# A two-layer graph kernel: more node rows held on chip, means folded into the centring, dense rows centred and summed on ScalarE

**Profile.** How to read it: one execution, slowest core, us unless ns; L and a number is a source line. 1 busy time by engine, 2 the same in 40 slices (tenths; PEclk the granted TensorE clock), 3 DMA queues, 4 the chain that set the end, 5 groups by cost and what they waited for, 6 DMA issues and landing times.

```text
span 1636.4 us, 20388 instructions
## 1 busy us (share of the span) xinstructions
PE 1094.1 (67%) x5054; PEld 796.5 (49%) x5054; DVE 1357.8 (83%) x4378; ACT 608.8 (37%) x1423; POOL 1066.2 (65%) x808
## 2 busy tenths in 40 slices
PE   4888888898898898700067777777777777780000
PEld 2666666666676667500045555555555555550000
DVE  6989999999999999600599999999999999973666
ACT  2545455444444444300144444444444444440000
POOL 6656578787766555666458888888888888862000
PEclk8656666666666666555566666666666666675555
DMA  7999976666666666322556666666666666636999
GB/s 237 318 313 315 320 200 156 149 149 148 158 140 147 142 142 152 61 10 10 165 162 160 156 159 161 156 161 164 155 164 159 160 162 157 159 52 212 414 414 378
DMA packets 165337, 298.63 MB, mean 182 GB/s; under 512 B 75034, under 2 KB 91627, under 8 KB 164324
## 3 DMA queue, kind: packets, MB, share of 16 engines
q1 hardware_dynamic: 89172, 253.42, 45.8%
q0 software_dynamic: 68992, 24.64, 17.5%
q10 hardware_dynamic: 7056, 19.27, 2.9%
HBM read 209.28 MB, written 127.50 MB: 206 GB/s over the span
## 4 chain that ended last, share of the span: by engine, by line
POOL 22%; DVE 20%; DMA 18%; issue 15%; PE 9%; ACT 1%; SPq 0%; POOLq 0%; ACTq 0%; DVEq 0%
POOL agg L454 14%; DMA kept_out<-x_mid 7%; PE ps_s L549 4%; POOL agg L497 3%; POOL nodes L413 3%; DVE same L824 3%; DMA agg<-y,once 2%; DMA agg<-ysq,once 2%; DVE ynrm L1037 2%; DVE x L1042 2%; PE ps_k L623 2%; POOL t L487 2%; DMA agg<-u,once 2%; DMA agg<-ynrm,once 2%; DVE ygam L1039 2%
## 5 line engine op out<-in xcount | busy, mean ns | idle before, releaser
L497 POOL DMA_INDIRECT agg<-sums,once x196 | 336.4, 1716 | 76.9 <-issue 57.7
L549 PEld LDWEIGHTS ps_s<-msg,same 128*128 128x128 f32 x1816 | 357.1, 302 | 33.5 <-issue 31.2
L549 PE MATMUL ps_s<-msg,same 128*128 128x48 f32 (+1 forms) x1816 | 361.9, 381 | 3.2 <-DVE msg L932 2.2
L413 POOL DMA_INDIRECT nodes<-in_table,dst_all x196 | 200.3, 1022 | 105.4 <-issue 52.5
L487 POOL DMA_INDIRECT t<-agg,src_all x196 | 211.1, 1077 | 84.3 <-issue 55.8
L623 PE MATMUL ps_k<-h_t,rw_sb 56*128 56x256 f32 x588 | 116.2, 508 | 152.9 <-issue 93.6
L623 PEld LDWEIGHTS ps_k<-h_t,rw_sb 56*128 56x128 f32 x588 | 59.1, 229 | 187.1 <-issue 108.2
L535 PE MATMUL ps_k<-types_lo,low_hot 128*128 128x392 bf16 x196 | 94.9, 484 | 66.6 <-DVE low_hot L798 46.3
L636 PE MATMUL ps_m<-hid,rw_sb 128*64 128x256 f32 x588 | 135.3, 630 | 0.0
L804 DVE SCALAR_TENSOR_TENSOR t<-iota_hi,hi_all,ps_k 128x392 f32<-128x392 f32 x196 | 113.8, 617 | 1.9 <-PE ps_k L536 1.5
L604 PE MATMUL ps_t<-ident,h 128*128 128x128 f32 x98 | 26.3, 359 | 129.7 <-DVE h L1031 124.3
(11 more groups left out here) (155 smaller groups left out, 2684.7 us busy)
## 6 DMA issues: line engine op xcount, KB each, us to landing
agg<-in_both SPq DMA_DIRECT2D x14, 2758.0 KB
t<-agg SPq DMA_DIRECT2D x49, 784.0 KB
kept<-kept_out SPq DMA_DIRECT2D x49, 404.0 KB
kept_in<-kept SPq DMA_DIRECT2D x49, 404.0 KB
agg<-bias_rows SPq DMA_DIRECT2D x49, 384.0 KB
x_mid<-x SPq DMA_DIRECT2D x49, 384.0 KB
rows<-in_src_rows SPq DMA_DIRECT2D x49, 256.0 KB
rows<-in_dst_rows SPq DMA_DIRECT2D x49, 256.0 KB
```

The lines of the kernel that those rows point to most:

```text
L413: pool.indirect_dma_start(nodes[s][:, t, :], None, table, bass.IndirectOffsetOnAxis(ap=dst_all[:, c:c + 1], axis=0)).then_inc(nodes_in[b % ...
L497: pool.indirect_dma_start(agg1, bass.IndirectOffsetOnAxis(ap=once1[b % LAG1][:, t:t + 1], axis=0), sums1[b % LAG1][:, t, :], None, compute ...
L549: last = mm(ps_s[:, t * width:(t + 1) * width], kept_same[:, at:at + P], m[:, v, :], start=(v == t), stop=(v == a + w - 1))
```

**Starting point.**

| | before |
|---|---|
| median of 3 runs | 1632.94 us (1632.65 to 1640.82) |
| profiled execution | 1638.52 us, span 1636.4 us |
| busy over the span | DVE 83%, PE 67%, POOL 65%, ACT 37% |
| stage one, 400 to 500 us | DVE 96.30, PE 90.49, ACT 48.82, POOL 70.55 us of 100 |
| 700 to 760 us | PE, DVE and ACT 0; POOL 38.15 us of 60 |
| stage two, 900 to 1100 us | DVE 185.81, PE 151.14, ACT 85.87, POOL 164.01 us of 200, in 119 POOL instructions |
| granted TensorE clock, mean | 0.614 of full speed |

**Reference program.**

```python
h = maximum(_layernorm(x, axis=-1), 0.0)
# layer 0: (src, dst), edge_attr, distances, node types and weights
gate = silu(edge_attr @ W1.T + b1) @ W2.T + b2
gate = gate + sum(emb[atom_z[src]] * (emb[atom_z[dst]] @ adaptW.T), axis=-1, keepdims=True)
msg = gate * h[dst] * (cw * mj)[:, None]
agg = segment_sum(msg, src) / clip(segment_sum(mj, src), 1e-8, None)[:, None]
x = x + (layernorm(h + agg) * gamma + beta)
# layer 1
h = maximum(_layernorm(x, axis=-1), 0.0)
h1 = relu(einsum('ni,rij->nrj', h, weight1) + bias1)
msg = einsum('nrj,rjo->nro', h1, weight2)[src, rel_type] * norm
x = x + relu(segment_sum(msg, dst) + bias2)
```

**Change tried.**

`AHEAD`, the ring of gathered blocks, grows from 24 to 34, and the gathers that run beside the adds are two tiles behind each block's four adds, in place of two tiles behind each pair of adds in the first blocks. All blocks sum over four tiles (`window0` gave pairs of tiles in the first ones). The x of the last 34 chunks stays in SBUF (`x_res`), so that its store to `x_mid` and its load in stage three fall away; tiles of stage one and of the later stages share the space. A mean of its own (a `tensor_scalar` by -1/48) is folded into the centring instruction (`scalar_tensor_tensor`) in both stages. The eight dense rows are no longer centred on VectorE: ScalarE takes each row with its mean as bias, in eight Square and eight ReLU instructions of 48 elements, each also summing its row (`accum_out`). `kept_out` has three slots in place of two, and `var` and its scaling are dropped.

```diff
-AHEAD = 24
+AHEAD = 34
 ARRIVE = 8
 LAG = 18
+KSLOTS = 3
 LAG1 = 4
 AHEAD1 = 6
-FIRST = 3
+FIRST = 4
+BEHIND = 2
...
-def window0(b):
-    return 2 if b < NBLOCK - PRERUN else TILES
-
-
-def window1(b):
-    return TILES
-
-
-def place(t, w):
-    return sum(P * (u % w + 1) for u in range(t))
-
-
-WIN = max(place(TILES, 2), place(TILES, TILES))
+def place(t):
+    return sum(P * (u + 1) for u in range(t))
+
+
+WIN = place(TILES)
...
+        x_res = sb("x_res", [P, RES * NR + TILES, H])
+
+        def x_rows(b):
+            if b < NBLOCK - RES:
+                return x2[b % 2][:, :, :]
+            at = (NBLOCK - 1 - b) * NR
+            return x_res[:, at:at + G, :]
...
-        x_last = [v[:, 0:PC] for v in (kept_out[0], kept_out[1], xt[0], xt[1])]
+        x_last = [v[:, 0:PC] for v in (kept_in[0], kept_in[1], kept_in[2], ygam[:, :, :].rearrange("p r h -> p (r h)"))]
         x_beta = [v[:, 0:NR, :] for v in x2]
-        out_sb = [v[:, :, :].rearrange("p r h -> p (r h)") for v in (rl[0], rl[1], sqd[0], sqd[1])]
+        out_sb = [t2[k // 2][:, :, :].rearrange("p r w -> p (r w)")[:, k % 2 * PC:(k % 2 + 1) * PC] for k in range(SLOTS)]
...
-                sp.dma_start(x_mid[b], x2[b % 2][:, TILES:G, :].rearrange("p r w -> p (r w)")).then_inc(x_stored[b % 2], 16)
+                if b < NBLOCK - RES:
+                    sp.dma_start(x_mid[b], x2[b % 2][:, TILES:G, :].rearrange("p r w -> p (r w)")).then_inc(x_stored[b % 2], 16)
                 if b + T2S < NBLOCK:
                     load_chunk(b + T2S)
-            sp.wait_ge(x_stored[0], 16 * uses(NBLOCK - 1, 2))
-            sp.wait_ge(x_stored[1], 16 * uses(NBLOCK - 2, 2))
+            for p in range(2):
+                sp.wait_ge(x_stored[p], 16 * ((NBLOCK - RES - 1 - p) // 2 + 1))
+
+            def load_mid(b):
+                if b < NBLOCK - RES:
+                    sp.dma_start(x_last[b % SLOTS][:, :], x_mid[b]).then_inc(last_in[b % SLOTS], 16)
+
+            for b in range(SLOTS):
+                load_mid(b)
             sp.wait_ge(S["added1"], 16 * COLS)
             for b in range(NBLOCK):
                 s = b % SLOTS
                 need(sp, S["out_done"], b - SLOTS + 1)
                 sp.dma_start(agg_last[s][:, :], agg1_chunks[b]).then_inc(last_in[s], 16)
-                sp.dma_start(x_last[s][:, :], x_mid[b]).then_inc(last_in[s], 16)
+                if b >= SLOTS:
+                    load_mid(b)
...
-                more = b + PRERUN
-                add0(b, 0)
-                add0(b, 1)
-                if more < NBLOCK:
-                    need(pool, S["hdst_done"], more - AHEAD + 1)
-                    need(pool, S["weight_done"], more - AHEAD + 1)
-                    gather_tile(more, 0)
-                    gather_tile(more, 1)
-                add0(b, 2)
-                add0(b, 3)
-                if more < NBLOCK:
-                    gather_tile(more, 2)
-                    gather_tile(more, 3)
+                for t in range(TILES):
+                    add0(b, t)
+                for c in range(PRERUN * TILES + BEHIND * b, PRERUN * TILES + BEHIND * (b + 1)):
+                    if c < COLS:
+                        if c % TILES == 0:
+                            room(c // TILES)
+                        gather_tile(c // TILES, c % TILES)
...
-                act.wait_ge(S["dc_done"], c + 1)
-                A(sqd[s][:, HR:NR, :], dc[:, :, :], ACT.Square).then_inc(S["sqd_done"], 1)
-                A(rl[s][:, HR:NR, :], dc[:, :, :], ACT.Relu).then_inc(S["rl_done"], 1)
+                act.wait_ge(S["dmean_done"], c + 1)
+                need(act, kept_stored[c % KSLOTS], 16 * (c // KSLOTS))
+                var_at = PC + G + TILES
+                for r in range(HR, NR):
+                    row = xn[s][:, (r - HR) * H:(r - HR + 1) * H]
+                    last = A(sqd[s][:, r, :], row, ACT.Square, bias=dmean[:, r - HR:r - HR + 1], scale=1.0,
+                             accum_out=kept_out[c % KSLOTS][:, var_at + r:var_at + r + 1])
+                last.then_inc(S["sqd_done"], 1)
+                for r in range(HR, NR):
+                    row = xn[s][:, (r - HR) * H:(r - HR + 1) * H]
+                    last = A(rl[s][:, r, :], row, ACT.Relu, bias=dmean[:, r - HR:r - HR + 1], scale=1.0,
+                             accum_out=rsum[s][:, r:r + 1])
+                last.then_inc(S["rl_done"], 1)
...
-                need(act, kept_stored[b % 2], 16 * (b // 2))
-                A(kept_out[b % 2][:, PC:PC + G], var[:, :], ACT.Sqrt, bias=eps[:, :], scale=1.0 / H).then_inc(S["std_done"], 1)
+                act.wait_ge(S["sqd_done"], b + 1)
+                need(act, kept_stored[b % KSLOTS], 16 * (b // KSLOTS))
+                A(kept_out[b % KSLOTS][:, PC:PC + G], kept_out[b % KSLOTS][:, PC + G:KEPT], ACT.Sqrt, bias=eps[:, :], scale=1.0 / H).then_inc(S["std_done"], 1)
...
             def dense_mean(c):
                 dve.wait_ge(S["dsum_done"], c + 1)
+                need(dve, S["rl_done"], c)
                 V.tensor_scalar(dmean[:, :], dsum[:, :], -1.0 / H, None, ALU.mult).then_inc(S["dmean_done"], 1)
-
-            def dense_centre(c):
-                dve.wait_ge(S["dmean_done"], c + 1)
-                need(dve, S["rl_done"], c)
-                need(dve, S["sqd_done"], c)
-                V.tensor_tensor(dc[:, :, :], xn[c % 2][:, :].rearrange("p (r f) -> p r f", f=H), cols(dmean[:, :], H),
-                                ALU.add).then_inc(S["dc_done"], 1)
 
             dense_sum(0)
             dense_mean(0)
-            dense_centre(0)
...
-                same_up_to(b, window0(b), src_all, ahead, 0, 2)
+                same_up_to(b, src_all, ahead, 0, 2)
+                same_up_to(b, src_all, ahead, 2, 3)
                 dve.wait_ge(S["xsum_done"], b + 1)
-                V.tensor_scalar(xmean[:, :], xsum[:, :], -1.0 / H, None, ALU.mult).then_inc(S["xmean_done"], 1)
-                same_up_to(b, window0(b), src_all, ahead, 2, 3)
-                dve.wait_ge(S["xmean_done"], b + 1)
                 need(dve, S["ecsq_done"], b)
-                V.tensor_tensor(ec[:, :, :], node[:, :, 0:H], cols(xmean[:, :], H), ALU.add).then_inc(S["ec_done"], 1)
-                same_up_to(b, window0(b), src_all, ahead, 3, 4).then_inc(S["same_done"], 1)
+                V.scalar_tensor_tensor(out=ec[:, :, :], in0=cols(xsum[:, :], H), scalar=-1.0 / H, in1=node[:, :, 0:H], op0=ALU.mult,
+                                       op1=ALU.add).then_inc(S["ec_done"], 1)
+                same_up_to(b, src_all, ahead, 3, 4).then_inc(S["same_done"], 1)
                 if b + 1 < NBLOCK:
                     dense_sum(b + 1)
                 dve.wait_ge(S["sqd_done"], b + 1)
-                need(dve, S["std_done"], b)
-                V.tensor_reduce(var[:, TILES:G], sqd[s][:, :, :], AX_X, ALU.add).then_inc(S["var_d_done"], 1)
+                keep = kept_out[b % KSLOTS]
+                need(dve, kept_stored[b % KSLOTS], 16 * (b // KSLOTS))
+                V.tensor_reduce(keep[:, PC + G + TILES:PC + G + TILES + HR], sqd[s][:, 0:HR, :], AX_X, ALU.add).then_inc(S["var_d_done"], 1)
                 dve.wait_ge(S["ecsq_done"], b + 1)
-                V.tensor_reduce(var[:, 0:TILES], ecsq[:, :, :], AX_X, ALU.add).then_inc(S["var_e_done"], 1)
+                V.tensor_reduce(keep[:, PC + G:PC + G + TILES], ecsq[:, :, :], AX_X, ALU.add).then_inc(S["var_e_done"], 1)
                 dve.wait_ge(S["same_done"], b + 1)
                 V.scalar_tensor_tensor(out=turned[:, :], in0=ahead[:, :], scalar=1.0, in1=turn0_all[:, at:at + TILES], op0=ALU.is_gt,
                                        op1=ALU.mult).then_inc(S["turned_done"], 1)
                 V.tensor_tensor(coef[:, :], node[:, :, H:H + 1].rearrange("p t o -> p (t o)"), cw_all[:, at:at + TILES],
                                 ALU.mult).then_inc(S["coef_done"], 1)
                 dve.wait_ge(S["rl_done"], b + 1)
-                V.tensor_reduce(rsum[:, :], rl[s][:, :, :], AX_X, ALU.add).then_inc(S["rsum_done"], 1)
-                dve.wait_ge(S["var_d_done"], b + 1)
-                dve.wait_ge(S["var_e_done"], b + 1)
-                need(dve, kept_stored[s], 16 * (b // 2))
+                V.tensor_reduce(rsum[s][:, 0:HR], rl[s][:, 0:HR, :], AX_X, ALU.add).then_inc(S["rsum_done"], 1)
                 if b + 1 < NBLOCK:
                     dense_mean(b + 1)
-                V.tensor_scalar(kept_out[s][:, PC + G:KEPT], var[:, :], EPS / H, EPS * EPS, ALU.mult, ALU.add).then_inc(S["es_done"], 1)
                 dve.wait_ge(S["turned_done"], b + 1)
                 need(dve, S["added0"], 16 * TILES * (b - LAG + 1))
                 V.tensor_tensor(once[b % LAG][:, :], key_all[:, at:at + TILES], turned[:, :], ALU.add).then_inc(S["once_done"], 1)
-                dve.wait_ge(S["rsum_done"], b + 1)
-                V.tensor_scalar(rmean[:, :], rsum[:, :], -1.0 / H, None, ALU.mult).then_inc(S["rmean_done"], 1)
                 if b + 1 < NBLOCK:
                     type_of(b + 1, 0)
```

(82 more changed lines are left out.)

178 lines of the change are left out of this document (79 added, 99 removed).

**Estimate beforehand.** The prediction took GpSimd's adds to bound stage one, GpSimd's issue stage two and the DMA engines stage three: 1633 - 22 - 2 - 32 = 1577 us, range 1548 to 1632.

**After the run.** Run time went down by 2.2%.

The changed kernel took 1595.12 us (median of 4 runs, 1592.45 to 1599.56) against 1633.03 us (1632.65 to 1640.82): a ratio of 0.9777, 95% interval 0.9755 to 0.9798. The profiled execution of the changed kernel has a span of 1591.2 us, 45.2 us less than the 1636.4 us of before.

| stretch | before, us | after, us | difference |
|---|---|---|---|
| start to first gather of stage two (end of stage one) | 781.9 | 784.1 | +2.2 |
| first gather to last add of stage two | 705.4 | 693.2 | -12.2 |
| last add to end (stage three) | 149.1 | 113.9 | -35.2 |

A forecast was written before the change was run, and what follows sets the result against it.

The forecast's parts named there:

- Stage one: Up to the first gather of stage two: GpSimd's adds set the end, near 760 instead of 782 us, 20 to 25 us less.
- Stage three: After the last add: DMA engines 98% busy; 34 of 49 chunks move two units instead of three, about 32 us less.
- Stage two: GpSimd's issue of 119 instructions, busy 164 of 200 us, sets the time; VectorE's savings are worth 2 us.
- The cost of one short instruction with its sum: ScalarE in stage one: 0.3 us each, so 4.8 us a block for sixteen, against about 0.8 for two long ones.
- The block period: Stage one's loop through ScalarE, VectorE and TensorE: about 14 to 14.7 us a block, with some 4 us of slack estimated.
- The gain from one wait a block: GpSimd's adds in blocks 0 to 17: about 11.2 instead of 13.6 us a block, 43 us less, some given back.
- The rival named in the prediction: Stage one: short instructions cost 0.4 us or more, loop 16.5 us, end near 850, kernel about 1665 us; chance of slower 0.12.
- the main line: Stage one: faster adds outweigh blocks of about 14 to 14.7 us; adds end near 760 us, 20 to 25 us less.

**Why the prediction was right in sign and the saving smaller than forecast.**

**The main cause.** The kernel is faster, 1595.12 against 1633.03 us, because stage three moves less data: with x of 34 chunks kept in SBUF it takes 113.9 us from the last add to the end, against 149.1. With no chunk kept it took 146.4 us again, and the kernel was no faster than before (1641.37 us, ratio 1.0005). Stage one, the larger hope, ended where it had been, at 784.1 against 781.9 us, because two of its changes cancel. The mark of the first gather of stage two shows both, in six kernels:

| first gather of stage two, us | dense rows on VectorE | row by row on ScalarE | on ScalarE, third slot for their loads |
|---|---|---|---|
| adds of the first blocks in pairs, two waits a block | 781.9 (before) | 839.7 | 787.7 |
| one wait a block, two gathers behind the adds | 743.6 | 784.1 (after) | 763.0 |

Down the left column, one wait a block gives 38 us; along the bottom, the dense rows on ScalarE take 40.5 us away. The lower kernels also have the folded means and the other parts of the change, but these hardly move the mark: the changed kernel with its first adds in pairs again reached it at 840.5 us, against 839.7 us in the upper row. With the dense rows back on VectorE and all else changed, the kernel took 1562.91 us.

**Stage three: right.** The prediction took 34 of 49 chunks moving two units of data in place of three, out of a stage bound by its DMA engines, for 32 us. Measured were 35.2 us between the two profiles, and 32.5 us when the held x alone was taken out. Over all profiles stage three took 113.9 to 114.6 us in the four kernels that hold x, and 148.8 to 149.2 us in the three built on the kernel before.

**Stage two: right in kind.** It said that GpSimd's issue bounds the stage, so that VectorE's savings are worth 2 us. Between 900 and 1300 us GpSimd waited 2.1 us for another engine or a landing in the kernel before and 5.2 us after; the rest was its own work and the distance between its instructions. The two profiles differ by 12.2 us there, but over eight profiles the stretch is 700.7 us on average with the folded means and 703.8 without, so the 2 us can be neither confirmed nor denied. A single pair of profiles would have told a wrong story here.

**Stage one: the term that failed.** The prediction gave 20 to 25 us less, and 2.2 us more was measured. It gave 43 us for one wait a block and took some 20 back, because adds can't pass the blocks that feed them. That path took almost nothing: from 240 us to the end of stage one GpSimd waited 1.2 us for a block's indices or messages, and 90 us for landed adds. What took the gain back was the late first add and the slower landings. This miss of some 24 us is more than the 18 us between the forecast 1577 and the measured 1595 us; the other two stages gave more than forecast in the two profiles. Its parts:

- The cost of one short instruction with its sum, estimated at 0.3 us, measured 0.32 us, of which about 0.10 us is an instruction of its own that reads the sum. The block period, forecast at 14 to 14.7 us, measured 14.6. The Trainium skill, page "ScalarE: Activation LUTs", section "What ACT_TABLE_LOAD costs", gives about 280 ns + 0.833 ns an element for an instruction with a bias taken from a tile, and an overlap of about 93 ns between two in a row. For 48 elements an estimate from these figures is 320 ns. The trace agrees: 325 to 327 ns busy, and the next instruction starts 0.22 us after it, so some 0.11 us overlap.
- The gain from one wait a block, forecast at 18 x 2.4 = 43 us, measured 39.2 us in the blocks 0 to 17, and 44.1 us (244.9 to 200.8) with the dense rows on VectorE in both kernels. It was sized right.
- The first mistake is that the start of the adds was taken as fixed. GpSimd first has to run the early gathers, which are paced by the blocks (8 waits of its own for `onehot` and 9 for `kept_out` between 100 and 232 us, 45.6 us in all). A longer loop made the first add come at 230.5 in place of 213.0 us, and since from there to the end of stage one the adds wait almost only for their own landing, this delays the end. With the dense rows back on VectorE the first add came at 212.0 us.
- The second mistake is that the rate of the adds was carried over unchanged: 11.2 us a block while the other engines work, 9.7 us after. The blocks 18 to 35 took 11.9 us each and the last thirteen 10.3. Two causes are seen. VectorE and TensorE now work until 735 in place of 682 us, so fewer of the last adds run alone; this is read from the times, and no run held it apart. And the loads of a block come in one burst: the queue of SyncE waits for the last of ScalarE's sixteen instructions (139.7 of 200 us, with the dense rows on ScalarE alone), and everything behind it in the queue waits as well. With a third slot for these loads the blocks 18 to 35 took 10.9 us each.

**How the burst was told from the longer loop.** With a third slot for the dense rows, the loads go early again while ScalarE does the same work and the loop keeps its 14.3 us a block. Added to the kernel before with only the dense rows moved, this took the time from 1686.89 to 1640.28 us, and GpSimd's waits for landed adds in 200 us of stage one from 29.5 to 4.9 us. So most of the loss there was the timing of the loads and not ScalarE's work; even the first add came 8.8 us earlier. In the changed kernel the same slot brought the time from 1595.12 to 1578.62 us, by the ratios about half of what the dense rows cost. That the share is smaller there may be because one wait a block meets fewer bursts than two. The trace shows the delay add by add. With only the dense rows moved, of the last adds before a wait, the third that met the least other traffic (the DMA engines 5% busy with it) landed 1.7 us after their issue ended, and the third that met the most (78%) after 4.6 us. This is read from one trace; that the loads are the cause, and not something that goes with them, rests on the third slot. The Trainium skill, page "DMA: Bandwidth & Descriptors", section "Queues, rings and completion order", says that each of the 16 engines takes turns between the queues that it has work for, and that the write that signals completion lands only after every earlier write from that engine, across its queues. By that rule an add's completion waits for the writes of loads that are ahead of it on the same engines, and the 1.7 and 4.6 us agree.

**What stays open.** Of the loss in the changed kernel, about half remains with the third slot. Against the kernel with the dense rows on VectorE, its stage one ends 19.4 us later: the first add comes 24.0 us later (236.0 us), the blocks 0 to 35 take 11.1 us less and the last thirteen 6.5 us more. Nothing separated the late start from the engines that work beside the adds for longer. Why stage one took 11.6 us more in the profile with no chunk of x held was not settled either; GpSimd waited 30.0 in place of 18.1 us for landed adds between 240 and 440 us there.

**The rival named in the prediction** put the cost of a short instruction at 0.4 us or more, for about 1665 us. The cost was 0.32 us, and the loop took 14.6 us a block. But its chain from a longer loop to a later end of stage one was sounder than the main line: the dense rows moved alone cost 51 us.

**What to carry to other kernels.**

Moving work to a less busy engine also moves the moment at which its input slots come free. Look at who waits for that moment in the DMA queue, and at everything queued behind that wait; a third slot of 1.5 KB a partition undid about three quarters of a loss of 3.0 percent. Where an engine off to the side ends a stage, ask of each change what it does to that engine's start and to its landing times, before counting what it does to the busiest engine. And take a difference of some 10 us between two single profiles for nothing until other profiles show the size of their spread.

**What was not expected of the hardware.**

- A ScalarE instruction with a sum over its row is followed by a second instruction, 0.19 us busy, which adds about 0.10 us to the distance: 0.32 us from pair to pair for 48 elements.
- An indirect add's landing depended on when the other loads were issued. With 146 GB/s of mean traffic in both kernels, the waits for landed adds in 200 us were 4.9 us with the loads spread and 29.5 us with them in bursts; a single add landed 1.6 us after its issue ended away from a burst and 4.7 us after it beside one.
- GpSimd took 1.54 us to issue an indirect add of 128 rows with the other engines idle, and 1.59 to 1.73 us on average with them working; the distance to the next instruction stayed 0.30 us.
